# Two early x pieces moved from SyncE's DMA queue to ScalarE's in a low-rank layer

### What is the reference?

```python
# x (128, 64, 256); u = v = fside (128, 1, 256, 16); b = cond (128, 1, 256)
z1 = jnp.einsum('bfi,bir->bfr', x, v[:, 0]) / inch      # inch = 256
z = jnp.einsum('bfr,bor->bfo', z1, u[:, 0]) / r         # r = 16
y = jnp.einsum('bfi,oi->bfo', x, W) + fc_bias + z + b
x = x + jax.nn.gelu(y, approximate=False)
```

### What does the change do?

The x half 1 pieces of groups 0 and 1 are no longer issued by SyncE between the x half 0 pieces. ScalarE issues both, behind the two weight halves and ahead of its wait for `zero` and its Gelu table load. SyncE issues x half 0 of group 0, x half 0 of group 1, the bias, and then goes on as before. Sizes, destinations and semaphores stay the same.

```diff
             for g in (0, 1):
                 load_piece(g, "x0")
-                load_piece(g, "x1")
             sp.dma_start(cond_fc[:, :], bias_in).then_inc(bias_landed, 16)
             for g, piece in ((0, "v"), (1, "v"), (2, "x0"), (2, "x1"), (3, "x0"), (3, "x1"),
                              (2, "v"), (3, "v"), (0, "u"), (1, "u")):
...
             for c in range(C):
                 act.dma_start(w_raw[:, c, :], wT[:, c, :]).then_inc(w_landed[c], 16)
+            at, n = PIECES["x1"]
+            for g in (0, 1):
+                act.dma_start(raw[g][:, at:at + n], packed[g, :, at:at + n]).then_inc(landed[g]["x1"], 16)
             act.wait_ge(zero_ready, 1)
             nc.scalar.activation(table[:, :], zero[:, :], ACT.Gelu)
```

### What did one profiled run look like?

The page is one execution under the profiler, slowest core; times in us unless marked ns, Lnnn a source line. Parts: engine busy times, 40 slices in busy tenths (PEclk is TensorE's granted clock), DMA queues, the critical chain, the costliest instruction groups (busy, mean ns, idle before and its releaser), DMA issues.

```text
span 71.1 us, 1762 instructions
## 1 busy us (share of the span) xinstructions
PE 66.9 (94%) x716; PEld 51.0 (72%) x716; DVE 47.8 (67%) x70; ACT 50.3 (71%) x86; POOL 12.1 (17%) x26
## 2 busy tenths in 40 slices
PE   5999999999999999999999999999999999999910
PEld 2326868688678887878878888878788868778900
DVE  1229874759999939833997397273987597474840
ACT  0859389158699399569987996089978993685520
POOL 3000400840395400030004000300013001200000
PEclk9999999999999999999999999999999999999995
DMA  0999999999999999999999998935252616036794
GB/s 0 218 393 376 310 379 421 390 411 434 398 411 418 428 406 368 375 418 428 387 385 380 348 361 350 393 119 207 92 212 83 270 35 281 14 124 279 305 335 136
DMA packets 7207, 21.47 MB, mean 302 GB/s; under 512 B 800, under 2 KB 2464, under 8 KB 7200
## 3 DMA queue, kind: packets, MB, share of 16 engines
q1 hardware_dynamic: 6912, 21.11, 77.6%
q10 hardware_dynamic: 288, 0.26, 1.2%
HBM read 12.98 MB, written 8.39 MB: 301 GB/s over the span
## 4 chain that ended last, share of the span: by engine, by line
PE 94%; DVE 1%; ACT 1%; issue 0%
PE py L364 63%; PE py L448 12%; PE pz L431 11%; PE py L455 5%; PE py L379 3%; DVE raw L312 1%; ACT py L246 1%
## 5 line engine op out<-in xcount | busy, mean ns | idle before, releaser
L364 PE MATMUL py<-x_hi,w_hi 128*128 128x512 f32 (+1 forms) x64 | 26.1, 408 | 0.0
L364 PE MATMUL py<-x_lo,w_hi 128*128 128x512 f32 (+1 forms) x64 | 24.7, 386 | 0.0
L364 PE MATMUL py<-x_hi,w_lo 128*128 128x512 f32 (+1 forms) x64 | 24.5, 383 | 0.0
L312 DVE TENSOR_TENSOR raw<-py,raw 128x512 f32<-128x512 f32 (+1 forms) x31 | 19.6, 667 | 6.8 <-ACT py L246 6.7
L246 ACT ACTIVATE py<-py 128x512 f32<-128x512 f32 (+1 forms) x31 | 16.4, 559 | 8.2 <-PE py L448 6.9
L293 DVE TENSOR_TENSOR x_lo<-raw,x_hi 128x1024 fp32r<-128x1024 f32 x12 | 16.5, 1378 | 5.5 <-ACT x_hi L228 5.5
L238 ACT COPY py<-bias 128x512 f32<-128x512 f32 (+1 forms) x29 | 15.6, 570 | 2.6 <-DVE raw L312 2.6
L364 PEld LDWEIGHTS py<-x_hi,w_hi 128*128 128x128 f32 x64 | 12.0, 188 | 3.7 <-ACT w_hi L219 0.2
L228 ACT CAST x_hi<-raw 128x1024 fp32r<-128x1024 f32 x12 | 12.5, 1042 | 2.1 <-DMA raw<-packed 2.1
L364 PEld LDWEIGHTS py<-x_hi,w_lo 128*128 128x128 f32 x64 | 12.0, 188 | 2.8 <-DVE w_lo L282 0.2
L201 POOL COPY z<-z 64x256 f32<-64x256 f32 x16 | 7.1, 442 | 39.2 <-DVE z L300 38.7
(11 more groups left out here) (20 smaller groups left out, 10.9 us busy)
## 6 DMA issues: line engine op xcount, KB each, us to landing
raw<-packed SPq DMA_DIRECT2D x12, 768.0 KB, 7.9
outT<-raw SPq DMA_DIRECT2D x14, 512.0 KB, 5.7
raw<-packed SPq DMA_DIRECT2D x8, 256.0 KB, 4.5
raw<-packed SPq DMA_DIRECT2D x8, 128.0 KB, 5.4
outT<-raw SPq DMA_DIRECT2D x3, 256.0 KB, 2.1
w_raw<-wT ACTq DMA_DIRECT2D x2, 128.0 KB, 3.8
outT<-raw SPq DMA_DIRECT2D x2, 128.0 KB, 2.1
cond_fc<-bias_in SPq DMA_DIRECT2D x1, 129.0 KB, 4.5
```

Of the source, the lines that this page charges most:

```text
L312: nc.vector.tensor_tensor(x, y_of(u), x, ALU.add).then_inc(added, 1)
L364: return nc.tensor.matmul(y_of(u), w[:, c, o * P:(o + 1) * P], x[g % XR][:, c * BANK + lo:c * BANK + hi], start=u < LATE_BIAS and (n, c) = ...
```

### How fast was the old version?

| | |
|---|---|
| median time of 3 runs | 72.83 us |
| profiled execution, its own time | 72.81 us |
| its span | 71.1 us |
| PE (matmul) busy | 66.9 us, 94% |
| ACT busy | 50.3 us, 71% |
| DVE busy | 47.8 us, 67% |
| mean granted TensorE clock | 0.99 |
| PE's share of the chain that ended last | 94% |
| moved by DMA | 21.47 MB, mean 302 GB/s |

### What was expected?

The prediction took TensorE's gapless chain of waits, from 0.84 to 67.76 us, to bound the kernel. It added 0.7 us of TensorE waiting in the first unit: 72.83 + 0.7 = 73.5 us, range 72.7 to 74.2.

### Did it help?

Change in run time: +1.5%.

| | before | after |
|---|---|---|
| median time | 73.18 us (72.64 to 73.81, 6 runs) | 74.09 us (73.71 to 74.88, 6 runs) |
| ratio, 95% interval | | 1.015 (1.0104 to 1.0196) |
| span of the profiled execution | 71.1 us | 72.2 us |
| first unit (raw matmuls) in its chain | 2.12 us | 3.25 us |

The change made the kernel slower by 1.5%, in the direction of the forecast. That ratio is about 1.1 us on 72.83, and the two medians lie 0.91 us apart, where 0.7 was forecast; the time lies inside the stated range. The ratio leaves out executions over 1.5% above the fastest of their kernel, the medians count all.

What follows compares the result with a forecast made beforehand.

Steps and rivals of the forecast that it cites:

- share the DMA engines with x half 0 of group 1 and the bias: First unit's second half: x half 1 of group 0, behind weight half 1, lands at 6.0 to 6.3 against a need at 5.33.
- ScalarE's two more issues would fit into its idle time: ScalarE before its first cast: two more issues put the table load 0.89 us back, covered by 1.10 us idle.
- all of TensorE's wait kept: From first unit to end: TensorE has no later idle time to catch up, so all 0.7 us stays.
- the size of the wait, 0.7 us: First unit's second half: TensorE waits 0.7 us for x half 1 of group 0.
- the low end: Landing of x half 1 of group 0: 0.67 us alone after 5.33, against 1.0 us if the bias shares the engines.
- the discount: ScalarE's queue: part of x half 1 of group 0 may move beside the weight's last packets; 0.7 us of waiting taken.
- The lower bound: Transfer of x half 1 of group 0: its 256 KB take 0.67 us alone after 5.33 at 389 GB/s.
- The starting point: Whole kernel before the change: 72.83 us, to which 0.7 us of waiting was added.
- whether TensorE could have used the piece at 5.33: First unit's second half: x half 1 of group 0 was taken as needed at 5.33, when its weights are loaded.

### Why the prediction had the cause right and the size wrong

**The main cause.** The piece x half 1 of group 0, the last input of the first unit's second half, lands at 6.23 us instead of 5.12, and so 0.96 us behind weight half 1 (5.27) instead of ahead of it. Moving this piece alone cost as much (74.35 us, ratio 1.0149, 1.0026 to 1.0271) as moving both (1.015, 1.0104 to 1.0196); moving two pieces of group 1 instead, with this one left where it was, cost nothing that can be measured (1.0009, 0.9957 to 1.006).

**Why it is late.** It was forecast that the piece, now behind weight half 1, would share the DMA engines with x half 0 of group 1 and the bias. That is what the traces show: between 4.3 and 5.3 us ScalarE's queue moved 0.23 MB and SyncE's 0.16 MB. With SyncE's queue held back until weight half 0 had landed, ScalarE's moved 0.33 MB in that stretch, and the piece landed at 5.17 us. Of the two, x half 0 of group 1 went mostly beside the weights ahead of the piece (weight half 1 landed at 4.53 us without it, at 5.27 with it), the bias beside the piece itself. The Trainium skill, "DMA: Bandwidth & Descriptors" (section on queues, rings and completion order), has each DMA engine take turns, packet by packet, between the queues that have work. The trace agrees in that both queues were served in the same microsecond, with 61.3% and 47.0% of the engines' time; the single turns it doesn't show here. What a second queue changed here was the order in which pieces land, not the rate: 369 GB/s from 4 to 6 us, against 389.

**What cost nothing.** The forecast held that ScalarE's two more issues would fit into its idle time. Its table load came at 2.69 instead of 1.73 us and its first cast at 4.32 as before.

**What is kept to the end.** The forecast had all of TensorE's wait kept. The end of TensorE's chain moved by 1.13 us, exactly as much as the first unit grew.

**The step that failed: the size of the wait, 0.7 us.** The forecast had bounds of 0.67 us (the piece alone at 389 GB/s) and 1.0 us (with the bias beside it), and then took the low end, because part of the piece might move beside the weight's last packets. It landed 0.96 us behind weight half 1, near the upper bound. ScalarE's queue had moved 0.27 MB by 4.8 us, and the weights alone are 0.26; from 4.8 to 5.8 us it moved 0.27 MB, with 0.11 on SyncE's. So next to nothing of the piece had gone beside the weights, and no row had supported the discount. The lower bound is what the piece takes alone: with SyncE's queue held back it landed 0.64 us behind weight half 1. The starting point was off as well: 72.83 us is the median of three executions between 72.64 and 73.69, a spread larger than the change forecast. Over six it is 73.18, so that 73.5 is only 0.32 us above it, where 0.91 was measured.

**What the forecast did not see: whether TensorE could have used the piece at 5.33.** It took TensorE to be ready then in every execution. TensorE begins slow, and in each trace the record of its full clock (2.4 GHz) begins at another moment. The first unit's matmuls agree with it: the second and the third start 0.85 us apart where that moment is 6.71 us, and 0.43 us where it is 4.80.

| execution | full clock from | last input lands | first unit ends |
|---|---|---|---|
| unchanged kernel | 4.80 us | 5.29 us | 6.54 us |
| unchanged kernel, second trace | 5.84 us | 5.24 us | 7.01 us |
| two pieces of group 1 moved instead | 6.71 us | 5.34 us | 7.50 us |
| the same, second trace | 4.78 us | 5.28 us | 6.53 us |
| changed kernel | 6.78 us | 6.23 us | 7.66 us |
| changed, but x half 1 of group 1 left on SyncE's queue | 6.14 us | 6.66 us | 7.89 us |
| changed kernel, two matmuls added between the halves | 4.02 us | 6.28 us | 7.51 us |

With an early full clock a landing about 1 us later costs about 1 us (6.54 against 7.51). With a late one it costs little (7.50 against 7.66), since the matmuls of the second half then begin only at 6.24 us although their inputs are there at 5.34. So the 1.13 us between the profiled executions of the unchanged and the changed kernel, with full clock from 4.80 and from 6.78 us, are mostly the clock: by the two rows with a late clock, about 0.16 us of them are the piece. That they come near the 1 us by which the piece is late is luck.

The spans say the same: 13 executions of the unchanged kernel on one chip took 70.9 to 72.0 us, 71.5 in the mean, and the six of the changed kernel 72.0 to 72.2, 72.1 in the mean. So the timed executions probably are of both kinds, and 1.015 an average over them. How it divides stays open, as only the profiled executions show the moment, and so does whether the change itself moves that moment: the changed kernel was profiled once. One profiled execution of each kernel is not enough to size this stage to a tenth of a microsecond.

### What carries over to other kernels?

Where one engine is busy from its first input to the end, look for the last input to land of its first work: a move that puts a less urgent transfer beside that one is paid for at the end, as far as the engine was ready to use the input. A second DMA queue added no bandwidth here, where the engines were already full (369 GB/s against 389); it decided who shares with whom, so place the pieces on the queues by when each is needed, not to even out the issues. When rows give a lower and an upper bound for a landing and the queues are saturated, take the upper one, unless a row shows the overlap. And before one trace is set against another, compare the moments at which TensorE came to its full clock.

### What did the runs show of the hardware that was not expected?

TensorE's rate at the start is not the same in each execution. With the same inputs there at 5.29 to 5.39 us, the first unit took 2.12, 2.59 and 3.08 us in three executions, with records of the full clock from 4.80, 5.84 and 6.71 us. The two weight loads of its second half came 0.19, 0.70 and 0.85 us apart. The row of the granted clock reads 1.00 from the start in all of them, since no record stands before that moment, so durations and distances of matmuls tell this stage better than that column.

The Trainium skill, "TensorE: Matmul & The Clock Gate" (Part 1, on the clock gate), says that the array starts at the lower of two clocks, 1.2 GHz, is let up to 2.4 GHz by activity, and that the place of this step differs from run to run. The distances agree: the warm-up matmuls (bf16, 512 columns) start 0.43 us apart, and the two of the same form that were added to the changed kernel, behind the start of the full clock, 0.22 us.
